# Two value portions per head group and bunched projections in an attention kernel

**Trace summary.** The page is one execution under the profiler, slowest core; times in us unless marked ns, Lnnn a source line. Parts: engine busy times, 40 slices in busy tenths (PEclk is TensorE's granted clock), DMA queues, the critical chain, the costliest instruction groups (busy, mean ns, idle before and its releaser), DMA issues.

```text
span 1832.9 us, 39182 instructions
## 1 busy us (share of the span) xinstructions
PE 1715.6 (94%) x13568; PEld 1122.9 (61%) x13568; DVE 1406.4 (77%) x5195; ACT 1124.8 (61%) x1608; POOL 994.1 (54%) x1518
## 2 busy tenths in 40 slices
PE   4899999999999999999999999999999999999986
PEld 3556666666666666666666666666666666666644
DVE  4778788777888777887777878877878777788761
ACT  3466666666666666666666666666666666666642
POOL 6456555556555556545556655555655555655521
PEclk9899999999999999999999999999999999999986
DMA  4322233321233331233332223332123333123300
GB/s 132 83 53 53 71 93 94 94 78 48 68 89 94 93 90 49 63 79 94 94 94 59 60 71 94 93 94 72 48 69 94 94 93 85 49 67 82 82 13 24
DMA packets 68355, 139.70 MB, mean 76 GB/s; under 512 B 7744, under 2 KB 42688, under 8 KB 68160
## 3 DMA queue, kind: packets, MB, share of 16 engines
q1 hardware_dynamic: 65856, 136.15, 28.9%
q10 hardware_dynamic: 2304, 1.05, 0.2%
HBM read 18.61 MB, written 16.78 MB: 19 GB/s over the span
## 4 chain that ended last, share of the span: by engine, by line
PE 85%; DVE 8%; ACT 4%; POOL 1%; issue 1%; DMA 0%; POOLq 0%; ACTq 0%; DVEq 0%
PE bank L585 39%; PE attn L656 16%; PE top L617 13%; PE score L634 10%; DVE top L546 5%; ACT probs L452 4%; PE bank L699 3%; PE bank L681 2%; DVE split_b L482 1%; DVE split_a L478 1%; DVE maxes L546 1%; PE bank L714 1%; POOL rows L316 0%; DMA x_in<-x 0%; POOL q_stack L380 0%
## 5 line engine op out<-in xcount | busy, mean ns | idle before, releaser
L546 DVE CUSTOM_DVE_ANT_0 top<-top,causal 128x512 f32<-128x512 f32 (+3 forms) x2048 | 949.9, 521 | 370.6 <-PE top L617 368.4
L452 ACT ACTIVATE probs<-score 128x1024 f32<-128x1024 f32 x640 | 658.0, 1028 | 432.7 <-PE attn L656 266.9
L355 POOL TENSOR_SCALAR_AFFINE_SELECT probs<-probs 128x256 f32<-128x256 f32 (+1 forms) x896 | 415.2, 478 | 783.7 <-ACT probs L452 779.5
L617 PE MATMUL top<-k_stack,q_stack 63*128 63x512 f32 (+3 forms) x2048 | 358.9, 377 | 12.7 <-DVE maxes L546 7.1
L656 PE MATMUL attn<-probs,v_ones 128*17 128x512 f32 (+3 forms) x4096 | 355.1, 442 | 1.0 <-POOL probs L355 1.0
L634 PE MATMUL score<-q_stack,k_stack 64*128 64x512 f32 (+3 forms) x2048 | 287.8, 330 | 32.0 <-ACT probs L452 31.9
L617 PEld LDWEIGHTS top<-k_stack,q_stack 63*128 63x128 f32 x2048 | 181.6, 186 | 191.5 <-issue 93.5
L546 DVE DVE_READ_ACCUMULATOR2_ANT maxes<- 128x1 f32 x2048 | 289.4, 141 | 0.0
L634 PEld LDWEIGHTS score<-q_stack,k_stack 64*128 64x128 f32 x2048 | 181.3, 188 | 56.1 <-ACT probs L452 32.4
L656 PEld LDWEIGHTS attn<-probs,v_ones 128*17 128x17 f32 x4096 | 81.5, 96 | 137.0 <-issue 77.7
L585 PE MATMUL bank<-xs,w_q 128*128 128x512 f32 x384 | 109.6, 423 | 9.1 <-POOL xs L320 9.1
(11 more groups left out here) (77 smaller groups left out, 2053.3 us busy)
## 6 DMA issues: line engine op xcount, KB each, us to landing
q_stack<-split_a SPq DMA_DIRECT2D x192, 256.0 KB, 4.5
k_stack<-split_b SPq DMA_DIRECT2D x192, 256.0 KB, 6.2
x_in<-x SPq DMA_DIRECT2D x32, 512.0 KB, 3.7
out<-total SPq DMA_DIRECT2D x32, 512.0 KB, 2.9
q_stack<-shifts ACTq DMA_DIRECT2D x128, 8.0 KB
probs<-wq_t SPq DMA_DIRECT2D x1, 256.0 KB, 4.1
probs<-wk_t SPq DMA_DIRECT2D x1, 256.0 KB, 4.3
probs<-wv_t SPq DMA_DIRECT2D x1, 256.0 KB, 4.1
```

The costliest lines, as they stand in the source:

```text
L355: ins = nc.gpsimd.affine_select(out=view, in_=view, compare_op=ALU.is_ge, fill=0.0, base=0, pattern=[[0, view.shape[1]], [1, P]], channel_ ...
L452: nc.scalar.activation(probs[:, j % NPB, :, :], score[:, :, :], ACT.Exp).then_inc(exp_done, 1)
L546: ins = nc.vector.tensor_tensor_reduce(out=part, in0=part, in1=causal[:, SEQ - keys:SEQ], scale=1.0, scalar=LOWEST, op0=ALU.add, op1=ALU.m ...
L617: ins = nc.tensor.matmul(top[u][:, at:at + keys], qs[rows_of, at_pair, tile * P:(tile + 1) * P], ks[rows_of, at_pair, 0:keys], start=True, ...
```

**Starting point.**

- time, median of 3 executions: 1828.01 us (1827.47 to 1836.78)
- profiled execution: its time, its span: 1834.64 us, 1832.9 us
- TensorE busy (matmul): 1715.6 us, 94%
- TensorE weight loads busy: 1122.9 us, 61%
- VectorE busy: 1406.4 us, 77%
- ScalarE busy: 1124.8 us, 61%
- GpSimd busy: 994.1 us, 54%
- chain that ended last: TensorE 85%, VectorE 8%, ScalarE 4%

**Task.**

```python
xn = _layernorm(x, axis=-1)
x = x + _L0_attn_ref(xn, q, k, v, o) + _L0_ffn_ref(xn, W_r, W_k, W_v, mu_r, mu_k)
...
# _L0_attn_ref
scores = jnp.einsum('bhqk,bhsk->bhqs', q, k) * scale
scores = jnp.where(causal, scores, -jnp.inf)
attn = jax.nn.softmax(scores, axis=-1)
...
# _L0_ffn_ref
xr = mu_r * x + (1.0 - mu_r) * x_prev
xk = mu_k * x + (1.0 - mu_k) * x_prev
r = jax.nn.sigmoid(jnp.einsum('btc,dc->btd', xr, W_r))
k = jnp.einsum('btc,dc->btd', xk, W_k)
out = r * jnp.einsum('btc,dc->btd', jnp.square(jax.nn.relu(k)), W_v)
```

**Patch.** The value products of a group come in two portions (two steps, then three) instead of three, sorted by tile of keys. The tables of work are rewritten: each step has either a portion or projections and transposes, the latter often two together. The transpose of a group's maxima (`s`) and its `shift` come two steps later. The probabilities have six buffers, numbered through the elements; the attention rows have their own buffer `o_rows`; one subtraction of the channel mix (`square` on VectorE, now `lo_square`) goes to GpSimd; the input is loaded one element earlier, with a semaphore for each buffer; banks are named one by one.

```diff
-    NPB = 4
+    NPB = 6
...
-    LOTS = [(g * GS + a, g * GS + z) for g in range(GROUPS) for a, z in ((0, 2), (2, 4), (4, 5))]
+    LOTS = [(g * GS + a, g * GS + z) for g in range(GROUPS) for a, z in ((0, 2), (2, 5))]
...
     PE_WORK = {
-        0: [("s", 1, 0), ("k", 1, 1)],
-        1: [("v", 0, 1)],
-        2: [("kf", 0, 1)],
-        3: [("ot", 0, -1), ("ot", 1, -1)],
-        4: [("v", 1, 1)],
-        5: [("s", 2, 0), ("ot", 2, -1), ("ot", 3, -1)],
-        6: [("kf", 1, 1)],
-        7: [("oc", 0, -1), ("oc", 1, -1)],
-        9: [("r", 0, 1)],
-        10: [("s", 3, 0), ("op", 0, -1)],
-        11: [("r", 1, 1)],
-        12: [("wv", 0, 1)],
-        13: [("xT", 0, 2), ("xT", 1, 2)],
-        14: [("wv", 1, 1)],
-        15: [("s", 0, 1)],
-        16: [("op", 1, -1)],
-        17: [("q", 0, 2)],
-        18: [("q", 1, 2)],
-        19: [("k", 0, 2)],
+        0: [("v", 0, 1), ("v", 1, 1)],
+        2: [("s", 1, 0), ("kf", 0, 1)],
+        4: [("ot", 0, -1), ("ot", 1, -1)],
+        5: [("kf", 1, 1), ("ot", 2, -1)],
+        7: [("s", 2, 0), ("ot", 3, -1), ("r", 0, 1)],
+        9: [("r", 1, 1), ("oc", 0, -1)],
+        10: [("xT", 0, 2), ("xT", 1, 2)],
+        12: [("s", 3, 0), ("oc", 1, -1), ("wv", 0, 1)],
+        14: [("wv", 1, 1), ("q", 0, 2)],
+        15: [("op", 0, -1), ("op", 1, -1)],
+        17: [("s", 0, 1), ("q", 1, 2)],
+        19: [("k", 0, 2), ("k", 1, 2)],
     }
...
     DVE_WORK = {
...
+        0: [("k", 0, 1)],
+        1: [("k", 1, 1), ("mix_r", 1, 1)],
+        2: [("stats", 0, 2), ("stats", 1, 2)],
+        3: [("stats", 2, 2), ("stats", 3, 2)],
+        4: [("moments", 0, 2), ("moments", 1, 2), ("moments", 2, 2), ("moments", 3, 2), ("ln", 0, 2)],
+        5: [("den", 0, -1), ("den", 1, -1), ("ot", 0, -1), ("ot", 1, -1)],
+        6: [("den", 2, -1), ("ot", 2, -1)],
+        8: [("den", 3, -1), ("ot", 3, -1)],
+        11: [("oc", 0, -1)],
+        13: [("wv", 0, 1), ("oc", 1, -1)],
+        15: [("wv", 1, 1), ("q", 0, 2), ("mix_k", 0, 2)],
+        16: [("op", 0, -1), ("mix_k", 1, 2)],
+        17: [("op", 1, -1)],
+        18: [("q", 1, 2)],
+        19: [("mix_r", 0, 2)],
     }
...
+                if kind == "lo_square":
+                    pool.wait_ge(act_hi, CH * p + m + 1)
+                    pool.wait_ge(squared, CH * p + m + 1)
+                    nc.gpsimd.tensor_tensor(split_a[:, 1, m, :], mixed[:, m, :], split_a[:, 0, m, :].bitcast(f32),
+                                            ALU.subtract).then_inc(act_split, 1)
...
-                lots_before = lot_of[j - NPB] + 1 if j >= NPB else lot_of[NS + j - NPB] + 1 - NL
-                wait(act, lot_done, NL * b + lots_before)
+
+                turns, at = divmod(NS * b + j - NPB, NS)
+                wait(act, lot_done, NL * turns + lot_of[at] + 1)
...
-                todo.sort(key=lambda x: x[0])
-                for _, j, u, at, at_pair, tile in todo:
+
+                todo.sort(key=lambda x: (0, 1, 3, 2)[x[4]])
+                for j, u, at, at_pair, tile in todo:
```

More of the change, by code:

```diff
@@ L93, in attention_and_channel_mix @@
+        14: [("wv", 1, 1), ("q", 0, 2)],
+        15: [("op", 0, -1), ("op", 1, -1)],
+        17: [("s", 0, 1), ("q", 1, 2)],
+        19: [("k", 0, 2), ("k", 1, 2)],
     }
     ACT_WORK = {
[L95 to L112, removed]
+        0: [("k", 0, 1), ("k", 1, 1)],
+        1: [("v", 0, 1), ("v", 1, 1)],
+        2: [("copy", 3, -1), ("hi_r", 0, 1)],
@@ new lines, in attention_and_channel_mix @@
+        3: [("s", 1, 0), ("shift", 1, 0), ("kf", 0, 1), ("hi_r", 1, 1)],
+        5: [("square", 0, 1)],
+        6: [("kf", 1, 1), ("square", 1, 1)],
+        7: [("copy", 0, 0)],
+        8: [("s", 2, 0), ("shift", 2, 0), ("r", 0, 1)],
+        10: [("r", 1, 1), ("oc", 0, -1)],
+        11: [("xT", 0, 2), ("xT", 1, 2)],
+        12: [("copy", 1, 0)],
+        13: [("s", 3, 0), ("shift", 3, 0), ("oc", 1, -1)],
+        15: [("q", 0, 2)],
+        16: [("hi_k", 0, 2)],
+        17: [("copy", 2, 0), ("hi_k", 1, 2)],
@@ L113, in attention_and_channel_mix @@
+        18: [("s", 0, 1), ("shift", 0, 1), ("q", 1, 2)],
     }
     DVE_WORK = {
[L115 to L131, removed]
+        0: [("k", 0, 1)],
[3 more added lines that the diff above has]
+        4: [("moments", 0, 2), ("moments", 1, 2), ("moments", 2, 2), ("moments", 3, 2), ("ln", 0, 2)],
@@ L132, in attention_and_channel_mix @@
+        5: [("den", 0, -1), ("den", 1, -1), ("ot", 0, -1), ("ot", 1, -1)],
[8 more added lines that the diff above has]
+        19: [("mix_r", 0, 2)],
     }
     POOL_WORK = {
-        0: [("lo_k", 1, 1)],
-        6: [("lo_r", 0, 1)],
@@ L136, in attention_and_channel_mix @@
[L136 to L147, removed]
+        3: [("lo_r", 0, 1)],
+        4: [("lo_r", 1, 1)],
+        5: [("rstd", 0, 2), ("square", 0, 1)],
@@ L148, in attention_and_channel_mix @@
+        6: [("rows", 0, 2), ("lo_square", 0, 1)],
+        7: [("rows", 1, 2), ("rows", 2, 2)],
+        8: [("rows", 3, 2), ("square", 1, 1)],
+        9: [("lo_square", 1, 1)],
+        12: [("x", 0, 2), ("x", 1, 2)],
+        13: [("d", 0, 2)],
+        14: [("d", 1, 2)],
+        17: [("lo_k", 0, 2), ("res", 0, 1), ("res", 1, 1)],
+        18: [("lo_k", 1, 2)],
+        19: [("res", 2, 1), ("res", 3, 1)],
     }
@@ L152, in attention_and_channel_mix @@
     SLOTS = [slot for j in range(NS) for slot in PE_WORK.get(j, [])]
-    bank_of = {(kind, m): n % NR for n, (kind, m, _) in enumerate(SLOTS)}
+    bank_of = {
[4 rows of a table added]
+    }
     def has(batch):
@@ L189, in attention_and_channel_mix @@
         rows = sb("rows", [P, TILES, D], f32)
+        o_rows = sb("o_rows", [P, TILES, D], f32)
         acc = [sb(f"acc{p}", [P, TILES, D], f32) for p in range(2)]
@@ L219, in attention_and_channel_mix @@
         ones_in = [sem(f"ones_in{p}") for p in range(2)]
-        x_loaded, x_used = sem("x_loaded"), sem("x_used")
+        x_loaded, x_used = [sem(f"x_loaded{p}") for p in range(2)], sem("x_used")
         bn_ready, moments_ready, ln_scalars, rstd_ready, rows_ready = (
@@ L254, in load_x @@
                 sp.dma_start(x_in[parity][:, :, :], x[p:p + 1, :, :].rearrange("b (t p) d -> p (b t) d", p=P)
-                             ).then_inc(x_loaded, 16)
+                             ).then_inc(x_loaded[parity], 16)
             load_x(0, 0)
@@ L285, in turn @@
             def turn(b, parity):
[L286 to L291, removed]
                 if has(b + 1):
@@ L298, in turn @@
                                  total[:, :, :]).then_inc(stored, 16)
+                if has(b + 3):
+                    if has(b + 1):
+                        sp.wait_ge(x_used, TILES * (b + 2))
+                    load_x(b + 3, 1 - parity)
             run(turn)
@@ L308, in work @@
                     nc.gpsimd.tensor_tensor(rstd[:, :], var_eps[:, :], minus_half[:, :], ALU.pow).then_inc(rstd_ready, 1)
-                    if has(p - 3):
-                        pool.wait_ge(filled["oc", 1], p - 2)
-                    elif not early(p, 1):
+                    if has(p - 1):
                         pool.wait_ge(filled["xT", 1], p)
@@ L348, in mask @@
                 pool.wait_ge(exp_done, NS * b + j + 1)
-                tiles = probs[:, j % NPB, :, :]
+                tiles = probs[:, (NS * b + j) % NPB, :, :]
                 if kind == 2:
@@ L444, in work @@
                         act.wait_ge(filled["ot", TILES - 1], p)
-                    act.wait_ge(lot_done, NL * p + 3 * (m + 1))
+                    act.wait_ge(lot_done, NL * p + 2 * (m + 1))
                     nc.scalar.copy(o_cols[:, m, :], attn[:, :]).then_inc(o_copied, 1)
             def exps(b, j):
-                lots_before = lot_of[j - NPB] + 1 if j >= NPB else lot_of[NS + j - NPB] + 1 - NL
-                wait(act, lot_done, NL * b + lots_before)
+                turns, at = divmod(NS * b + j - NPB, NS)
+                wait(act, lot_done, NL * turns + lot_of[at] + 1)
                 act.wait_ge(score_filled, NS * b + j + 1)
-                nc.scalar.activation(probs[:, j % NPB, :, :], score[:, :, :], ACT.Exp).then_inc(exp_done, 1)
+                nc.scalar.activation(probs[:, (NS * b + j) % NPB, :, :], score[:, :, :], ACT.Exp).then_inc(exp_done, 1)
             def turn(b, parity):
@@ L493, in work @@
                                                    x_cols[:, m, 1:SEQ + 1], ALU.mult, ALU.add).then_inc(mix_summed, 1)
[L494 to L498, removed]
                 if kind == "den":
@@ L506, in work @@
                     dve.wait_ge(inv_ready, TILES * p + m + 1)
-                    nc.vector.tensor_tensor(rows[:, m, :].rearrange("p (h d) -> p h d", h=HEADS), per_head[:, :, 0:DH],
+                    nc.vector.tensor_tensor(o_rows[:, m, :].rearrange("p (h d) -> p h d", h=HEADS), per_head[:, :, 0:DH],
                                             inv_den[:, m, :].unsqueeze(2).to_broadcast([P, HEADS, DH]), ALU.mult
@@ L524, in work @@
                 if kind == "stats":
```

(18 more changed lines are left out.)

**Forecast.** TensorE was taken to set the pace, busy 53.02 of 55 us. Per element, 1.5 us of boundaries plus 1.8 of old waits less 1.9 of new ones gave 1.4, times 32 about 45 us off: 1785 us, range 1750 to 1818.

**Outcome.** New time over old: 1.0924, so slower.

The changed kernel takes 2000.81 us (1996.89 to 2003.83), the kernel before 1830.49 us in the same comparison: a ratio of 1.0924, 95% interval 1.0886 to 1.0962. It is slower by 170 us, 5.3 us for each of the 32 elements.

What follows compares the result with a forecast made beforehand.

Steps and rivals of the forecast that it cites:

- the shift's load looks hidden even two steps later: On the DMA load of a group's shift: issued two steps later, it was claimed to cost TensorE nothing; no size given.
- the whole gain of 1.4 us: Net forecast gain per element: 1.5 plus 1.8 less 1.9 us, times 32 about 45 us off.
- the waits of before, 1.8 us an element: TensorE's waits on ScalarE and VectorE, as before a score; six probability buffers should mostly remove them, near 1.8 us.
- The boundaries: On TensorE, changes between forms of product: ten to eleven fewer per element, estimated 0.14 us each, 1.5 us saved.
- VectorE's price: New waits on VectorE in steps with a portion and no projection: 1.5 to 2 us per element, 1.9 in the sum.
- 0.8 us in each of seven short steps: TensorE waits for VectorE and ScalarE in seven more short steps: 5.6 us per element, near 1900 us; slower had 0.12.

**Why the prediction was wrong.**

It forecast 1785 us, faster; the changed kernel took 2000.8 us, slower than the kernel before by a ratio of 1.0924.

**The main cause.** Two waits of TensorE before score products, in the first steps of an element, and the clock that fell behind them. First, the copies of the value projection were put into ScalarE's step 1, where they wait for the last value portion of the element before; ScalarE works in order, so the exponential of step 2 waits behind them and TensorE stands 1.75 us. Second, the shift of the second head group (the small DMA that loads a group's negated maxima into the stacked queries), issued two steps later, came into DMA engines full of the twelve 256 KB loads that stack queries and keys, and was there only 4.93 us after its issue; TensorE stood another 2.16 us. With the copies moved behind that exponential and this one shift moved back to step 0 the kernel took 1837.8 us: 163 of the 170 us are these two, with what they cost in clock.

**Together they gave more than one by one.** The copies moved alone gave 33 us, the shift alone 79 us, both 163. A little of this is that a TensorE that comes earlier waits longer for the shift: with the copies moved alone its wait before that product rose from 2.5 to 3.0 us on average. But the idle time before score products went down by 36.4 and 73.1 us with the single moves and by 112.3 with both, nearly the sum. Most of the rest, by an estimate, is the clock. The part of it that was not granted (one less the mean granted clock, 0.952, 0.951, 0.967 and 0.985, times the span) is 96 us in the changed kernel, 97 with the copies moved, 63 with the shift moved, 28 with both. So the single moves won back at most 33 us of clock, both 68; TensorE waited in part of that time, so these are upper bounds.

That traffic is what makes the load late is shown by leaving out four of the twelve stack loads and moving nothing: 90 us off, and no such wait before score products left.

**The step that failed: "the shift's load looks hidden even two steps later".** The prediction put this load at nothing and gave no time for it; it counted the slack in steps. The slack is the time from the issue to the product. In the kernel before it was 8.1 us (first line: ScalarE's queue, second: TensorE):

```profile
893.84 0.53 ACTq L440 DMA_DIRECT2D q_stack<-shifts  x1
```

```profile
901.91 0.44 PE L634 MATMUL score<-q_stack,k_stack 64*128 64x512 f32 x2
```

In the changed kernel it is some 2.8 us (issued at 926.44, and TensorE stood ready from 929.21), and the load needed 4.93. This shift, of the four in an element, is the one that meets the stack loads. It met them before, too: there the engines were full from about 893 to 906 us, and 8.1 us were enough. The load that was put at nothing cost 73.0 us of TensorE's waits, some 2.4 us an element, more than the whole gain of 1.4 us that was forecast.

**The other step that failed: that the waits of before, 1.8 us an element, should mostly go.** Six buffers did remove the exponentials' waits on the portions (266.9 us of ScalarE before, none after), and the 0.8 us of TensorE before a transpose of maxima went. But other waits came in their place: even with both main waits cured, TensorE's list from 300 to 1700 us has 42.0 us of waits, against 46.7 in the kernel before. And the sum has no term for what the moved pieces wait for: the copies' condition on the last portion is in the code of ScalarE, and it cost 1.75 us in an element.

**The boundaries were too dear.** 0.14 us each for eleven, 1.5 us an element, was the estimate. A portion joined to another saved 0.13 us, four times an element, 0.5 us in all. Two projections with nothing between them, both of the keys, took 2.99 us instead of twice 1.59, so 0.19 us less; but the second of the two value projections, the second of the two output projections and the first projection of step 14 each had 0.2 to 0.4 us of wait for VectorE in front. With both waits cured the projections took 22.65 us an element against 22.33 before: no saving.

**VectorE's price fits in size; that it is all VectorE's is not shown.** 1.9 us an element of new waits was forecast. With both waits cured, maxima and score products took 18.31 us against 16.16, 2.15 more, and the waits of their weight loads on VectorE's maxima were 127.0 us in 1400 against 37.6. But with half of the columns left out of VectorE's maxima in both kernels these products still took 17.69 us against 15.64, 2.05 more. That VectorE's load is what keeps the cured kernel from being faster is shown by the times with that half: 1765.3 us against 1791.3 for the kernel before, while with whole maxima it is 1837.8 against 1829.3. The time came back in the projections of the cured kernel, 1.35 us an element; some 0.7 us of this are waits of TensorE for three other results of VectorE, 17.6 us from 300 to 1700 us with whole maxima and none with half. The maxima and score products fell by only 0.62 us, about as in the kernel before.

**The clock took a part.** The mean granted clock was 0.952 in the changed kernel, 0.983 before, 0.985 with both moves; from 300 to 1700 us it was 0.95, 1.00 and 1.00. After the waits of TensorE it fell in many elements, to 0.72 on average in one stretch of 6 us, and eight transposes took 1.97 us there instead of 1.09. In those elements the waits were paid again just behind them. The page "TensorE: Matmul & The Clock Gate" of the Trainium skill, section "Part 1: The HAM clock gate", says that a hardware monitor sets the clock, half or full, by how busy TensorE has been of late. The trace agrees, with 0.72 in that stretch and 1.00 from 300 to 1700 us in the two kernels without the two waits; but not each such wait brought a fall, the next element kept 1.00 from 926 to 938 us.

**Slower was held possible for another reason:** 0.8 us in each of seven short steps, near 1900 us. With both waits cured, maxima and score products cost 2.15 us an element more in all twenty steps together, not 5.6; no run prices the seven steps by themselves. That the kernel did become slower bears this rival out in direction alone: the loss lay in steps 2 to 4.

**What to carry to other kernels.**

When work moves between steps of a software pipeline, write down for each moved piece what it waits for and what stands behind it on its in-order engine: a copy that must wait belongs behind the exponential that feeds TensorE. Count the slack of a small load in microseconds from its issue to its use, against the traffic of those very microseconds, by the DMA slices. Where two waits stand in a row, undo both before judging either: here single cures gave 33 and 79 us, both 163, because the clock stayed at 1.00 only when both were gone.

**What the runs showed of the hardware.**

From the issue of an 8 KB load on ScalarE's queue to the product that waited for it 4.93 us went by, and 5.74 us in the run with the copies moved (issued at 913.51, its product at 919.25), while SyncE's queue had the DMA engines full; with them idle the product ran without a wait 2.27 us after the issue. The delay was before the load's first packet, some 3 us after the issue against some 1.1. A queue of its own did not let it past. It did not have to wait for all of the traffic either: its packets were through by 930.4, and SyncE's loads moved on behind them.

The page "DMA: Bandwidth & Descriptors" of the Trainium skill, section "Queues, rings and completion order", says that each engine serves its queues in turn, and that a transfer's semaphore signal lands only after every earlier write of that engine, whatever the queue. The trace agrees with the first statement in that packets of both queues moved between 929.4 and 930.4 us (18 of ScalarE's, 74 of SyncE's); it does not show what held the small load's first packet for 3 us. The second statement no run here tests: the delay was already in the packets.
